# Layer 1's sparse layer: rows weighted on ScalarE, summed four wide on VectorE, and GpSimd left with the gathers

## What was changed

For each group of four rows:

- GpSimd only issues the gathers; its copy or addition of 256 numbers is gone, and with it `half_sum`.
- ScalarE scales all four upper halves by their weights, where it scaled one. Of the four dot products it sums two, where it summed four.
- VectorE multiplies two lower halves, where it multiplied four, and takes the other two dot products by one `tensor_tensor_reduce` each. Its three weighted additions to x are gone; in their place it adds the four scaled rows as one operation of 4 x 256 to a tile `wide` (the first two groups of a tile together in one), and after 8 groups folds `wide` to 256 numbers by two additions and adds it to x with a third.
- A fetch now waits for the wide addition that used up its place in the ring, and the ring has 6 groups, where it had 5. The scratch for DMA descriptors is set to 4,096 bytes, where it had the default.
- `plan()` gives the shared banks away while it orders the work, to whichever user is next, instead of in the order in which they were built. `DUR` and `PREFER` have other values, so the order of instructions changes on every engine, in every layer.

The diff, cut to its core:

```diff
 U = SP_ // 16
 EXT = T + SP_
 TOPC = 6
-RING, GRP = 20, 4
+RING, GRP = 24, 4
 SLOTS = RING // GRP
+BY_ACT = 2
 NG = PH * TOPK // GRP
...
@@ -77,23 +78,25 @@
...
-             ew=0.41, ad=1.6, ga=0.42, Q=5.6, lg2=5.0, gu2=0.69, y2=1.5, ks3=1.5, vs3=1.5, tp=2.8, tw=1.4, tq=2.6, y3=0.85, l3=1.0, lg3=6.5,
+             th=1.5, sc=2.0, lg2=1.4, gu2=1.1, K3=1.3, V3=1.2, q3=1.55, co=1.0, tp=0.5, o3=1.1, lg3=0.6, gt3=0.6),
+    DVE=dict(kv=3.1, N1=2.05, N3=0.97, p1=1.45, t=0.64, y=0.43, h0=0.7, y0=0.43, sm1=3.9, gu1=0.69, mu=1.6,
+             ew=0.41, ad=1.25, ga=1.6, Q=5.6, lg2=5.0, gu2=0.69, y2=1.5, ks3=1.5, vs3=1.5, tp=2.8, tw=1.4, tq=2.6, y3=0.85, l3=1.0, lg3=6.5,
              be3=1.9, u3=0.98),
-    POOL=dict(bo=3.2, gf=5.1, ad=0.8, bo3=5.6))
+    POOL=dict(bo=3.2, gf=5.0, bo3=5.6))
 SIGNAL, LAND, BIAS_LATER = 0.22, 4.0, 10.0
 
 
 
 PREFER = dict(
...
@@ -134,19 +137,18 @@
 
     def kv(layer, b):
         item = (layer, b)
-        shared.append(("kv",) + item)
         old = (layer - 1, 2 * b + 1) if layer else None
-        k1 = add("PE", ("kv",) + item, 3.6, ld["kv", layer], ("SP", ("in", "ctx")), ("SP", ("in", "const")), banks[0])
+        k1 = add("PE", ("kv",) + item, 3.6, ld["kv", layer], ("SP", ("in", "ctx")), ("SP", ("in", "const")),
+                 old and ("PE", ("r",) + old + (1,)), ld["rope", 2 * b] if layer == 2 else None)
...
@@ -256,18 +257,17 @@
             out = add("DVE", ("y1", c, i), 0.43, p)
             outs.append(out)
         for g in range(UNITS * c, UNITS * (c + 1)):
-            first, back, last = g % NG == 0, g - SLOTS, g % NG == NG - 1
+            back, last = g - SLOTS, g % NG == NG - 1
             i = g // NG % TI
-            f = add("POOL", ("gf", g), 4.0, t, back >= 0 and ("POOL", ("ad", back)), back >= 0 and ("DVE", ("ad", back)),
-                    land=LAND)
-            m = add("DVE", ("mu", g), 1.3, f, g and ("DVE", ("mu", g - 1)))
+            f = add("POOL", ("gf", g), 4.0, t, back >= 0 and ("DVE", ("ad", back + (back % NG == 0))), land=LAND)
+            m = add("DVE", ("mu", g), 1.9, f, g and ("DVE", ("mu", g - 1)), g >= 4 and ("DVE", ("ew", g - 4)))
             a = add("ACT", ("th", g), 2.5, m, g >= 4 and ("DVE", ("ew", g - 4)))
             e = add("DVE", ("ew", g), 0.45, a, g >= 4 and ("ACT", ("sc", g - 4)))
-            s = add("ACT", ("sc", g), 0.5, e)
-            add("DVE", ("ad", g), 1.65, e, outs[i], g and ("DVE", ("ad", g - 1)))
-            p = add("POOL", ("ad", g), 0.8, s, g and ("POOL", ("ad", g - 1)), first and g and ("DVE", ("ga", g - 1)))
+            s = add("ACT", ("sc", g), 2.0, e)
+            if g % NG:
+                p = add("DVE", ("ad", g), 1.25, s, g % NG == 1 and g > 1 and ("DVE", ("ga", g - 2)))
             if last:
-                add("DVE", ("ga", g), 0.45, p, ("DVE", ("ad", g)))
+                add("DVE", ("ga", g), 1.6, p, outs[i])
         return out, t
 
...
@@ -452,13 +445,26 @@
     free, begin, waiting = {}, {n: 0.0 for n in todo}, {n: len(first) for n, (_, first, _) in todo.items()}
     order = {e: [] for e in ("PE", "ACT", "DVE", "POOL", "SP")}
     ready = {e: [n for n in todo if n[0] == e and not waiting[n]] for e in order}
+    holder, banks_free, shared = None, 0.0, []
+
+    def earliest(n):
+        if n in gives_back:
+            return float("inf") if holder else max(begin[n], banks_free)
+        return begin[n]
+
     while any(ready.values()):
-        t, e = min((max(free.get(e, 0.0), min(begin[n] for n in nodes)), e) for e, nodes in ready.items() if nodes)
-        n = max((n for n in ready[e] if begin[n] <= t + 0.05), key=lambda n: rank[n])
+        t, e = min((max(free.get(e, 0.0), min(earliest(n) for n in nodes)), e) for e, nodes in ready.items() if nodes)
+        n = max((n for n in ready[e] if earliest(n) <= t + 0.05), key=lambda n: rank[n])
+        assert t < float("inf")
         ready[e].remove(n)
         dur, _, land = todo[n]
-        free[e] = max(t, begin[n]) + dur
+        free[e] = max(t, earliest(n)) + dur
         order[e].append(n[1])
+        if n in gives_back:
+            holder = gives_back[n]
+            shared.append(n[1])
+        elif n == holder:
+            holder, banks_free = None, free[e] + SIGNAL
         for m, lag in after[n]:
...
@@ -509,7 +514,7 @@
         R_PROBS, R_OUN, R_ODEN, R_RING, R_F, R_XG = 0, 4096, 6144, 6208, 6208 + RING * 2 * D, 6208 + RING * 2 * D + 4352
         bufR = sb("bufR", [P, R_XG + 2 * TI * D])
         gate2 = sb("gate2", [P, KT * E2])
-        half_sum = sb("half_sum", [P, D])
+        wide = sb("wide", [P, GRP, D])
         prob = [sb(f"prob{z}", [P, P]) for z in range(2)]
...
@@ -631,6 +636,9 @@
 
         def chunk(layer, c):
             return POS[layer, c]
+
+        def added(g):
+            return g // NG * (NG - 1) + max(g % NG, 1)
 
         def unit_bank3(c, y):
...
@@ -1195,24 +1198,24 @@
             act = eng.activation
             own = Own(eng, own_act)
 
-            def gathered_sums(g):
+            def tangent(g):
                 at = GRP * (g % SLOTS)
                 eng.wait_ge(f1_mu, g + 1)
                 if g >= 4:
                     eng.wait_ge(f1_ew, g - 3)
-                for j in range(GRP):
+                for j in range(BY_ACT):
                     row = ring[:, at + j, 0:D]
                     own.mark(act(row, row, ACT.Identity, accum_out=dots[:, g % 4, j:j + 1]))
+                eng.wait_ge(f1_dot, (GRP - BY_ACT) * (g + 1))
                 own.wait()
                 act(thalf[:, g % 4, :], dots[:, g % 4, :], ACT.Tanh, scale=0.5).then_inc(f1_th, 1)
 
             def weighted_rows(g):
                 at = GRP * (g % SLOTS)
                 eng.wait_ge(f1_ew, g + 1)
-                for j in (3,):
+                for j in range(GRP):
                     row = ring[:, at + j, D:2 * D]
-                    ins = act(row, row, ACT.Copy, scale=ew[:, g % 4, j:j + 1])
-                ins.then_inc(f1_wt, 1)
+                    act(row, row, ACT.Copy, scale=ew[:, g % 4, j:j + 1]).then_inc(f1_wt, 1)
 
...
@@ -1406,33 +1410,45 @@
             def multiply(g):
                 c, i, at = g // UNITS, g // NG % TI, GRP * (g % SLOTS)
                 eng.wait_ge(gathered[g % SLOTS], 16 * GRP * (g // SLOTS + 1))
-                rows = ring[:, at:at + GRP, 0:D]
-                tt(rows, rows, cast(xg[c % 2][:, i, :].unsqueeze(1), [P, GRP, D]), ALU.mult).then_inc(f1_mu, 1)
+                if g >= 4:
+                    eng.wait_ge(f1_ew, g - 3)
+                    eng.wait_ge(f1_th, g - 3)
+                rows = ring[:, at:at + BY_ACT, 0:D]
+                tt(rows, rows, cast(xg[c % 2][:, i, :].unsqueeze(1), [P, BY_ACT, D]), ALU.mult).then_inc(f1_mu, 1)
+                for j in range(BY_ACT, GRP):
+                    row = ring[:, at + j, 0:D]
+                    eng.tensor_tensor_reduce(row, row, xg[c % 2][:, i, :], 1.0, 0.0, ALU.mult, ALU.add, dots[:, g % 4, j:j + 1])\
+                        .then_inc(f1_dot, 1)
 
             def weights_of(g):
                 c, s, at = g // UNITS, g % 4, g % UNITS * GRP
                 eng.wait_ge(f1_th, g + 1)
                 if g >= 4:
-                    eng.wait_ge(f1_wt, g - 3)
+                    eng.wait_ge(f1_wt, GRP * (g - 3))
                 own.link(stt(ew[:, s, :], dots[:, s, :], 0.5, prob[c % 2][:, at:at + GRP], ALU.mult, ALU.mult))
                 stt(ew[:, s, :], thalf[:, s, :], 1.0, ew[:, s, :], ALU.add, ALU.mult).then_inc(f1_ew, 1)
 
+            def weighted(g):
+                at = GRP * (g % SLOTS)
+                return ring[:, at:at + GRP, D:2 * D]
+
             def add_rows(g):
-                x, at = x_sb[:, g // NG, :], GRP * (g % SLOTS)
-                eng.wait_ge(f1_ew, g + 1)
-                if g % NG == 0:
-                    eng.wait_ge(f1_x, g // NG + 1)
-                if g:
-                    eng.wait_ge(f1_acc, g)
-                own.link(stt(x, ring[:, at, D:2 * D], ew[:, g % 4, 0:1], x, ALU.mult, ALU.add))
-                own.link(stt(x, ring[:, at + 1, D:2 * D], ew[:, g % 4, 1:2], x, ALU.mult, ALU.add))
-                stt(x, ring[:, at + 2, D:2 * D], ew[:, g % 4, 2:3], x, ALU.mult, ALU.add).then_inc(f1_acc, 1)
-
-            def add_half(g):
+                eng.wait_ge(f1_wt, GRP * (g + 1))
+                if g % NG == 1:
+                    if g > 1:
+                        eng.wait_ge(f1_tile, g // NG)
+                    tt(wide[:, :, :], weighted(g - 1), weighted(g), ALU.add).then_inc(f1_acc, 1)
+                else:
+                    eng.wait_ge(f1_acc, added(g - 1))
+                    tt(wide[:, :, :], wide[:, :, :], weighted(g), ALU.add).then_inc(f1_acc, 1)
+
+            def add_sum(g):
                 x = x_sb[:, g // NG, :]
-                eng.wait_ge(f1_half, g + 1)
-                eng.wait_ge(f1_acc, g + 1)
-                tt(x, x, half_sum[:, :], ALU.add).then_inc(f1_tile, 1)
+                eng.wait_ge(f1_acc, added(g))
```

(72 more changed lines are left out.)

54 lines of the change are left out of this document (21 added, 33 removed), and 3 rows, old and new, of the table DVE.

## What the kernel has to compute

```python
def reference(x, ctx_1024, ...):
...
    def _L1_ffn_ref(hidden_states, w_queries, keys, down_embed, up_embed, w_gate, w_up, w_down):
...
        b, t, d = hidden_states.shape
        h, nk, _, n = keys.shape
        k = TOP_K
        q = (hidden_states @ w_queries.T).reshape(b, t, 2, h, n)
        sim = jnp.einsum('btphn,hkpn->pbthk', q, keys)
        sx, ix = jax.lax.top_k(sim[0], k)
        sy, iy = jax.lax.top_k(sim[1], k)
        all_scores = (sx[..., :, None] + sy[..., None, :]).reshape(b, t, h, k * k)
        all_idx = (ix[..., :, None] * nk + iy[..., None, :]).reshape(b, t, h, k * k)
        scores, pos = jax.lax.top_k(all_scores, k)
        indices = jnp.take_along_axis(all_idx, pos, axis=-1)
        de = down_embed[indices]
        ue = up_embed[indices]
        ew = jnp.einsum('btd,bthkd->bthk', hidden_states, de)
        ew = jax.nn.silu(ew) * jax.nn.softmax(scores, axis=-1)
        experts_states = jnp.einsum('bthk,bthkd->btd', ew, ue)
        mlp = jax.nn.silu(hidden_states @ w_gate.T) * (hidden_states @ w_up.T) @ w_down.T
        return mlp + experts_states
...
    x = x + _L0_xattn_ref(_layernorm(x, axis=-1), ctx_1024, ctx_1024, L0_xattn_Wq, L0_xattn_b_q, L0_xattn_Wk, L0_xattn_b_k, L0_xattn_Wv, L0_xattn_b_v, L0_xattn_Wo, L0_xattn_b_o)
    x = x + _L0_ffn_ref(_layernorm(x, axis=-1), L0_ffn_fast_b, L0_ffn_w_fc, L0_ffn_w_proj, L0_ffn_u, L0_ffn_v, L0_ffn_gate)
    x = x + _L1_xattn_ref(_layernorm(x, axis=-1), ctx_1024, L1_xattn_wq_w, L1_xattn_wk_w, L1_xattn_wv_w, L1_xattn_dense_w, L1_xattn_wq_b, L1_xattn_wk_b, L1_xattn_wv_b, L1_xattn_dense_b)
    x = x + _L1_ffn_ref(_layernorm(x, axis=-1), L1_ffn_w_queries, L1_ffn_keys, L1_ffn_down_embed, L1_ffn_up_embed, L1_ffn_w_gate, L1_ffn_w_up, L1_ffn_w_down)
    x = x + _L2_xattn_ref(_layernorm(x, axis=-1), ctx_1024, ctx_1024, L2_xattn_Wq, L2_xattn_Wk, L2_xattn_Wv, L2_xattn_Wo)
    x = x + _L2_ffn_ref(_layernorm(x, axis=-1), L2_ffn_gate_weight, L2_ffn_w_gate, L2_ffn_w_up, L2_ffn_w_down, L2_ffn_ws_gate, L2_ffn_ws_up, L2_ffn_ws_down)
    x = x + _L3_xattn_ref(_layernorm(x, axis=-1), ctx_1024, ctx_1024, L3_xattn_Wq, L3_xattn_bq, L3_xattn_Wk, L3_xattn_bk, L3_xattn_Wv, L3_xattn_bv, L3_xattn_Wo, L3_xattn_bo)
    x = x + _L3_ffn_ref(_layernorm(x, axis=-1), L3_ffn_Wg, L3_ffn_We, L3_ffn_be)
    return x
```

## The kernel as it stood

| | us |
|---|---|
| median of 3 runs | 1632.24 (1630.46 to 1638.76) |
| the profiled execution, its own time | 1628.38 |
| its span in the profile | 1626.6 |

### Profiler output for the unedited kernel

The page is one execution under the profiler, slowest core; times in us unless marked ns, Lnnn a source line. Parts: engine busy times, 40 slices in busy tenths (PEclk is TensorE's granted clock), DMA queues, the critical chain, the costliest instruction groups (busy, mean ns, idle before and its releaser), DMA issues.

```text
span 1626.6 us, 18807 instructions
## 1 busy us (share of the span) xinstructions
PE 1292.7 (79%) x5862; PEld 649.2 (40%) x5862; DVE 1095.3 (67%) x2921; ACT 817.1 (50%) x2055; POOL 688.3 (42%) x705
## 2 busy tenths in 40 slices
PE   4879888775678869577576767777898999989998
PEld 3345444242244524333322533433454454534444
DVE  6531515869998786799899998798683233336455
ACT  2244453457657758656666558658743432230200
POOL 2000000088888887874888788878400010010000
PEclk8699998887789879779777879988999999999999
DMA  6000000076656666852667756665300031002000
GB/s 229 23 1 1 10 0 8 14 182 177 163 154 175 180 172 162 229 151 78 179 181 185 215 168 182 178 178 160 89 12 13 1 111 47 1 27 72 1 13 26
DMA packets 59956, 168.67 MB, mean 104 GB/s; under 512 B 15760, under 2 KB 20944, under 8 KB 59216
## 3 DMA queue, kind: packets, MB, share of 16 engines
q0 software_dynamic: 40960, 134.25, 30.6%
q1 hardware_dynamic: 18896, 33.22, 6.2%
HBM read 162.61 MB, written 4.82 MB: 103 GB/s over the span
## 4 chain that ended last, share of the span: by engine, by line
PE 37%; POOL 24%; DVE 18%; issue 11%; ACT 4%; DMA 4%; SPq 2%; DVEq 0%; POOLq 0%; ACTq 0%
POOL bufR L1841 20%; PE psum L1180 7%; PE psum L1042 4%; DVE bufB L1537 3%; POOL half_sum L1855 3%; DMA bufR<-in_table,rowid 3%; PE psum L1054 2%; PE psum L1124 2%; PE psum L1099 2%; PE psum L846 2%; PE psum L969 2%; PE psum L977 2%; PE psum L813 1%; DVE bufR L1410 1%; ACT bufR L1277 1%
## 5 line engine op out<-in xcount | busy, mean ns | idle before, releaser
L1841 POOL DMA_INDIRECT bufR<-in_table,rowid x512 | 552.7, 1080 | 240.0 <-issue 125.5
L1205 ACT ACTIVATE bufR<-bufR 128x256 f32<-128x256 f32 x512 | 205.7, 404 | 78.4 <-DVE bufR L1410 77.7
L1410 DVE TENSOR_TENSOR bufR<-bufR 128x1024 f32<-128x1024 f32 x128 | 158.5, 1240 | 55.3 <-DMA bufR<-in_table,rowid 54.9
L846 PE MATMUL psum<-bufB 32*128 32x308 f32 x768 | 98.3, 589 | 102.0 <-DVE bufB L1537 83.7
L1042 PE MATMUL psum<-xtf,wf 128*128 128x512 f32 x320 | 152.3, 620 | 19.3 <-DVE x_sb L1694 13.1
L1537 DVE TENSOR_REDUCE bufB<-psum 128x8 f32<-128x1232 f32 x96 | 137.9, 1437 | 35.7 <-PE psum L846 35.2
L1868 POOL TENSOR_TENSOR x_sb<-x_sb,wattn 128x256 f32<-128x256 f32 x16 | 11.0, 728 | 263.0 <-DMA wattn<-in_attn 160.0
L1861 POOL TENSOR_TENSOR x_sb<-x_sb,wattn 128x256 f32<-128x256 f32 x32 | 23.5, 763 | 230.4 <-DMA wattn<-in_attn 154.5
L1473 DVE TENSOR_TENSOR x_sb<-x_sb,psum 128x256 f32<-128x256 f32 x128 | 50.4, 417 | 104.8 <-PE psum L977 64.1
L1214 ACT ACTIVATE bufR<-bufR,ew 128x256 f32<-128x256 f32 x128 | 63.6, 503 | 101.4 <-DVE ew L1418 101.1
L1054 PE MATMUL psum<-wf,bufR 128*128 128x256 f32 x320 | 91.0, 437 | 28.4 <-DVE bufR L1685 26.4
(11 more groups left out here) (237 smaller groups left out, 2466.6 us busy)
## 6 DMA issues: line engine op xcount, KB each, us to landing
bufR<-in_table,rowid POOLq DMA_INDIRECT x512, 4.3
wf<-in_ffn SPq DMA_DIRECT2D x2, 2304.0 KB, 15.0
bufR<-in_ffn SPq DMA_DIRECT2D x1, 2696.5 KB, 16.5
wattn<-in_attn SPq DMA_DIRECT2D x4, 641.0 KB, 5.9
wf<-in_rope SPq DMA_DIRECT2D x4, 512.0 KB, 5.8
bufB<-in_ffn SPq DMA_DIRECT2D x1, 2048.0 KB, 8.5
scr_corr<-bufR SPq DMA_DIRECT2D x16, 128.0 KB, 2.3
bufR<-scr_corr SPq DMA_DIRECT2D x4, 512.0 KB, 4.7
```

The costliest lines, as they stand in the source:

```text
L846: ins = mm(psum[:, z, 0:PAR * S], q[r, g, i * P:(i + 1) * P], keysm[r, g, b, :, 0:S], start=True, stop=True)
L1205: own.mark(act(row, row, ACT.Identity, accum_out=dots[:, g % 4, j:j + 1]))
L1410: tt(rows, rows, cast(xg[c % 2][:, i, :].unsqueeze(1), [P, GRP, D]), ALU.mult).then_inc(f1_mu, 1)
L1841: eng.indirect_dma_start(ring[:, s * GRP + j, :], None, io["table"], bass.IndirectOffsetOnAxis(ap=rowid[c % 2][:, at + j:at + j + 1], axis ...
```

## On the chip

Run time stayed within half a per cent, down by 0.49%.

| | us |
|---|---|
| after, median of 18 runs | 1626.0 |
| before, median of 18 runs beside it | 1633.2 |
| ratio after to before | 0.9951 (0.9936 to 0.9967) |
| the profiled execution of after, its span | 1627.73, 1626.0 |

The gain is 8 us, where 42 were forecast. One of the 18 runs of after took 1709.2 us at a lower granted clock (0.773, the others 0.867 to 0.879); the ratio leaves it out.

What follows compares the result with a forecast made beforehand. The prediction took GpSimd, with VectorE close behind, to bound the gather stage: 52 us off GpSimd's path, less 10 to 15 given back by VectorE, plus a few us of hidden waits, gain about 40, so 1590 us, range 1560 to 1630.

Steps and rivals of the forecast that it cites:

- GpSimd sets the pace of the gathers, and its additions put 52 us on its path: Layer 1's gather stage, 325 to 1180 us: GpSimd sets the time; of its additions' 90 us the chain holds about 52.
- VectorE's load stays about the same: Layer 1's gather stage: VectorE gets 370 us of new work for 390 us removed, no real relief.
- ScalarE can take 384 more scalings: Layer 1's gather stage: 384 more scalings of 503 ns, 193 us, on ScalarE, 62 to 73% busy and off the chain.
- VectorE, near 95% busy, gives 10 to 15 us back: Gather stage: VectorE can't be filled much beyond 95%, so perhaps 10 to 15 of the 52 us saved are lost.
- The freer order of the shared banks and the larger ring hide a few microseconds: Gather stage: the larger ring and the shared banks' freer order hide some waits, worth a few us.
- Behind the gathers TensorE is 80 to 90% busy on layer 3, which moves forward as a whole: After the gather stage: TensorE, 80 to 90% busy, works on layer 3, which needs all chunks and moves forward as a whole.
- The way to a slower time that the prediction named: Gather stage: scalings and wide sum hold back gathers, or smaller scratch adds 0.1 us per gather; about 1645 us, chance 0.10.

## Afterwards

### Why the prediction was wrong

The prediction put 1590 us, a gain of about 40 us; 8 us came (ratio 0.9951). The main cause of the small gain is the new instruction order. With the change's arithmetic kept and only the order of the kernel before put back, the kernel took 1595.46 us, 35 us less than with its own order. (Differences between kernels are taken from the ratios to the kernel before, which took 1641.3 us beside this run and 1633.2 beside the kernel after: 0.9735 against 0.9951.)

- **GpSimd sets the pace of the gathers, and its additions put 52 us on its path.** Right. With nothing but those additions left out of the kernel before, the four stretches in which gathers are issued fell from 803 to 743 us and the time by 57 us, to 1576.07 us (ratio 0.9652). With an addition for every four gathers put back on GpSimd in the kernel after, the time rose by 75 us, to 1707.72 (ratio 1.0411). Both edits moved VectorE's busy time too, by 42 us down and 39 us up, so not all of either number is GpSimd's own time.
- **VectorE's load stays about the same.** Right for the work itself, wrong for the engine. The sum was 370 us put on for 390 taken off; its total busy time fell by 51 us, from 1095 to 1044. Most of that is not the new arithmetic: with nothing but GpSimd's sums left out of the kernel before, VectorE's busy time fell by 42 us, to 1053, and the new arithmetic in the same order came to 1045. Without GpSimd's sums the three weighted additions, which the prediction priced at up to 605 ns, took 490 ns each. Part of what was counted as VectorE's work was time that GpSimd's sums cost it.
- **ScalarE can take 384 more scalings.** Right. With three of the four scalings left out of the kernel after, the time stayed (1628.64 us, ratio 0.9962).
- **VectorE, near 95% busy, gives 10 to 15 us back.** The size fits, to within about 11 us, and the reason only in part: the kernel with the new arithmetic in the old order is 14 us slower than the old kernel without GpSimd's sums. VectorE is no fuller in it (busy for 1045 us against 1053), but the gathers are issued in 765 us against 743. Leaving the two dot products out of the kernel after, 84 us of VectorE's busy time, gained 14 us. No run splits the first 14 us between the new sequence of operations, the wider ring, the smaller scratch and the old order itself, in which a wide addition stands where the additions of the next group stood.
- **The freer order of the shared banks and the larger ring hide a few microseconds.** Wrong, and this is the step that failed. The new order was taken for free or slightly useful; it cost 35 us. What was forecast of it is there: with the new arithmetic the gathers are issued in 746 us in the new order and in 765 in the old. (No run shows the ring's share.) But 48 us are lost in two other places. One is the gap before the third chunk of tokens, 49 us in the new order and 26 in the old. Its indices are ready hardly earlier than before (its first gather starts at 750.9 us, before at 752.6), so that the 23 us by which the second chunk's gathers end earlier became idle time of GpSimd; with the new arithmetic in the old order it starts at 737.5. The other is the end, which is the next step.
- **Behind the gathers TensorE is 80 to 90% busy on layer 3, which moves forward as a whole.** Wrong for the same reason. From the last gather to the end passed 472 us before and 505 after. TensorE is busy 94% of that stretch in both, it has layer 2's matmuls in it too, and the new order leaves 2,141 matmuls for it where the old one left 2,032: 473 us of busy time against 442. In the old order with the new arithmetic the stretch is 480 us, with 2,036 matmuls. With 108 matmuls of layer 2's feed-forward taken out of that stretch of the kernel after it is 474 us. The page of before showed TensorE near full there, and idle for 23 to 31% in two stretches of the gather stage. The stage is where layer 2's matmuls have to be done, and the diff said that every engine's order was new. Whether the order left as many of them in the stage should have been a term of the sum.

The way to a slower time that the prediction named, gathers held back by the longer sequence of scaling and summing or by the smaller scratch, came about in part. In one and the same order, that of the kernel before, the gathers were issued in 765 us with the new arithmetic, ring and scratch, and in 743 with the old ones and GpSimd's sums left out. GpSimd waited 59 us for VectorE's wide additions in the first, and 41 us for the scaled row and the old additions in the second. In the new order the new arithmetic takes 746 us, so the new order makes up for it there. No run shows a cost of the smaller scratch by itself.

The Trainium skill, page "Perfetto Trace Analysis", section "Optimization Strategies", says to keep the matmul engine as highly used as possible and, while it waits, to work on the engines that block it. By that rule a relief of GpSimd is worth what TensorE makes of it, and the traces agree. Between the first and the last gather TensorE was busy for 569 us of 798 after the change. In the kernel before with GpSimd's sums left out it was busy for 583 us of 777: more work in less time (2,592 matmuls against 2,488), and the end 57 us earlier.

What stays open is which part of the new order costs: the shared banks given out by the plan, the changed durations or the changed preferences. They all act through the same order, and they were only undone together. Nor is TensorE's clock told apart from the order: between the first and the last gather the granted clock of the kernel after was 0.83 in the mean, and 0.86 with the old order put back (the kernel before had 0.83 too), and over the whole span the same 5,862 matmuls took 1299 us of busy time and 1281.

### What to carry to other kernels

When a change re-plans a kernel whose engines run fixed orders, treat the order as a change of its own: run the new arithmetic in the old order, and the smallest relief alone in the old kernel, and compare both with the whole. When a stage gets shorter, count what work of the engine that fills the next stage was done inside it: matmuls that are no longer done inside it are paid behind it, here with 33 us for 31 us of busy TensorE. And a wait that stays at the same time of the clock while the work ahead of it got faster (here the indices of the third chunk of tokens) says that another chain holds it.

### What the runs showed of the hardware

Instructions of VectorE that nobody changed got faster when GpSimd's additions were left out. The three weighted additions of the kernel before, and the same three with GpSimd's sums left out (groups: count, busy us, mean ns):

```profile
L1428 DVE SCALAR_TENSOR_TENSOR x_sb<-bufR,ew,x_sb 128x256 f32<-128x256 f32 x128 | 77.5, 605 | 4.6
L1429 DVE SCALAR_TENSOR_TENSOR x_sb<-bufR,ew,x_sb 128x256 f32<-128x256 f32 x128 | 68.9, 538 | 4.6
L1427 DVE SCALAR_TENSOR_TENSOR x_sb<-bufR,ew,x_sb 128x256 f32<-128x256 f32 x128 | 66.6, 520 | 1.6 <-DVE ew L1418 0.3
```

```profile
L1428 DVE SCALAR_TENSOR_TENSOR x_sb<-bufR,ew,x_sb 128x256 f32<-128x256 f32 x128 | 62.8, 491 | 4.6
L1429 DVE SCALAR_TENSOR_TENSOR x_sb<-bufR,ew,x_sb 128x256 f32<-128x256 f32 x128 | 62.7, 490 | 4.6
L1427 DVE SCALAR_TENSOR_TENSOR x_sb<-bufR,ew,x_sb 128x256 f32<-128x256 f32 x128 | 62.6, 489 | 1.6 <-DVE ew L1418 0.3
```

520 to 605 ns became 489 to 491, 25 us in all. The Trainium skill, page "SBUF — State Buffer", section "Who interferes with whom", says that a VectorE instruction with two inputs in SBUF contends with a GpSimd instruction that reads SBUF, and that the second to issue waits. These traces agree: the additions have two such inputs, GpSimd's sums read SBUF, and with them gone 31 to 115 ns of each addition are gone, while an addition of 128 x 256 with one of its inputs in PSUM stayed the same (417 and 418 ns). The effect differs from line to line: the product of 128 x 1024, with two inputs in SBUF, went from 1240 to 1221 ns only. The addition of 128 x 256 put on GpSimd in the kernel after took 601 ns at the least and 759 in the mean; that fits, but no run shows that the difference is waiting for VectorE.

The other thing is how little ScalarE's load mattered: 144 us less busy time of an engine that was busy for 71% of the time from 600 to 700 us and for 74% from 900 to 1000 did not change the time (1628.64 us, ratio 0.9962, with three of the four scalings left out of the kernel after, whose ratio is 0.9951).
